# A recommendation tower on eight cores: thirteen whole tables, one of them native, and a first layer in five steps

### What is the reference?

```python
e = jnp.stack([tbl_0[ids[:, 0]], ..., tbl_25[ids[:, 25]]], axis=1)      # 2048 x 26 x 128
combined = jnp.concatenate([e, dense_x[:, None, :]], axis=1)
interact = jnp.einsum('bfd,bgd->bfg', combined, combined)
z = interact[:, triu_i, triu_j]                                         # 351 pairs
h = jnp.concatenate([z, dense_x], axis=1)                               # 479
h = jnp.maximum(h @ W_top1 + b_top1, 0.0)                               # 512
h = jnp.maximum(h @ W_top2 + b_top2, 0.0)                               # 256
y = h @ W_top3
```

### What does the change do?

Thirteen tables are whole, one of them (the seventh) native and twelve split; each is loaded by a DMA of its own, and a low part comes in two pieces only for the first two and the last three tables. 26 gathers are left instead of 28; the padding of `embT` is cleared ahead of them in two instructions, and the dense vector is copied in eight pieces, one behind every third gather. The order of the fills changes, with three gathered groups between and behind the interactions instead of two. High parts are made up to six fills ahead. The first layer has three direct steps instead of four; the rest pairs come in five blocks of 126 rows in all, each with a DMA of its own for each half tile, and `rest` lies in `raw` instead of `emb`.

```diff
-NHOT = 12
+NHOT = 13
-LOADS = [[0], [1], [2, 3, 4], [5, 6, 7], [8, 9], [10, 11]]
+LOADS = [[t] for t in range(NHOT)]
-NATIVE = [0, 1, 2]
-SPLIT = [3, 4, 5, 6, 7, 8, 9, 10, 11]
+NATIVE = [6]
+SPLIT = [t for t in range(NHOT) if t not in NATIVE]
 NHIGH, NLOW = 5, 4
-AHEAD = 4
+AHEAD = 6
-NDIRECT = 4
+NDIRECT = 3
 FIRST_DIRECT = NF + 1 - NQ * NDIRECT
-NREST = FIRST_DIRECT - 1
+REST_A, REST_B = range(0, FIRST_DIRECT - 1), range(1, FIRST_DIRECT)
+REST_BLOCKS = [(range(0, 7), range(7, 15)), (range(0, 6), range(1, 7)), (range(7, 11), range(11, 15)),
+               (range(7, 10), range(8, 11)), (range(11, 14), range(12, 15))]
-PAD_SIZE, DENSE_SIZE = 16, 32
-PIECES = ([("pad", 0, b) for b in range(0, P, PAD_SIZE)] + [("dense", 0, b) for b in range(0, P, DENSE_SIZE)]
-          + [("pad", 1, b) for b in range(0, P, PAD_SIZE)] + [("dense", 1, b) for b in range(0, P, DENSE_SIZE)])
-FIRST_PIECE = 2
+DENSE_SIZE = 32
+PIECES = [(s, b) for s in range(NTILE) for b in range(0, P, DENSE_SIZE)]
+FIRST_PIECE, EVERY = 3, 3
-EARLY = [("O", 0), ("O", 1), ("T", 0, 0), ("O", 2), ("O", 3), ("T", 0, 1), ("O", 4), ("O", 5), ("T", 0, 2),
-         ("O", 6), ("T", 0, 3), ("O", 7), ("O", 8), ("T", 1, 0), ("O", 9), ("T", 1, 1), ("O", 10), ("O", 11)]
-LATE = [("T", 1, 2), ("T", 1, 3)]
+EARLY = [("O", 0), ("O", 1), ("O", 2), ("T", 0, 0), ("O", 3), ("O", 4), ("O", 5), ("T", 0, 1), ("O", 6), ("O", 7),
+         ("O", 8), ("T", 0, 2), ("O", 9), ("T", 0, 3), ("O", 10), ("T", 1, 0), ("O", 11), ("O", 12)]
+LATE = [("T", 1, 1), ("T", 1, 2), ("T", 1, 3)]
...
-        rest = [emb[s][0:NREST, 0:NREST, :] for s in range(NTILE)]
+        rest = [raw[0:len(REST_A), CH0[t]:CH0[t] + len(REST_B), :] for t in REST_TABLES]
...
+        def low_parts(t):
+            half = NCH[t] // 2
+            return [(0, half), (half, NCH[t])] if t < 2 or t >= NHOT - 3 else [(0, NCH[t])]
...
-                    sp.dma_start(z[0:NREST * NREST, REST, part_cols(s, part)], rest[s][:, :, part_cols(0, part)]
-                                 ).then_inc(rest_in[s][part], 16)
+                    for n, (rows, columns) in enumerate(REST_BLOCKS):
+                        sp.dma_start(z[REST_ROW[n]:REST_ROW[n + 1], REST, part_cols(s, part)],
+                                     rest[s][rows[0]:rows[-1] + 1, columns[0] - 1:columns[-1], part_cols(0, part)]
+                                     ).then_inc(rest_in[s][part], 16)
...
+            for s in range(NTILE):
+                nc.gpsimd.memset(embT[:, cols(s), NF + 1:PITCH], 0.0).then_inc(pad_zero, 1)
             pool.wait_ge(clamped, 3)
...
+            rounded = 0
             for j in range(NPAIR_HOT):
                 keep_behind(j)
+                if j > 0 and rounded < PAIR:
+                    make_high(rounded)
+                    rounded += 1
...
+            empty(NEARLY + 1)
             place_dots(0, 0)
-            last = len(FILLS) - 1
-            dve.wait_ge(filled, last + 1)
-            empty_features(nc.vector.tensor_copy, last, emptied_by_vector)
...
             for n in range(NEARLY):
-                if n == 2:
+                if n == 1:
                     pe.wait_ge(behind_ready, NPAIR_HOT)
                 fill(n)
...
             interact(0, 0)
             fill(NEARLY)
+            fill(NEARLY + 1)
             interact(0, 1)
-            fill(NEARLY + 1)
+            fill(NEARLY + 2)
```

More of the change, by code:

```diff
@@ L46 @@
 PAIR = 2
-NPAIR_HOT = NHOT // PAIR
-assert NHOT % PAIR == 0
+NPAIR_HOT = -(-NHOT // PAIR)
 NPLACE = 2
-NATIVE = [0, 1, 2]
-SPLIT = [3, 4, 5, 6, 7, 8, 9, 10, 11]
-assert sorted(NATIVE + SPLIT) == list(range(NHOT))
+NATIVE = [6]
+SPLIT = [t for t in range(NHOT) if t not in NATIVE]
+FIRST_READ = [0, 1, 2]
 NHIGH, NLOW = 5, 4
-AHEAD = 4
+AHEAD = 6
 SPLIT_CH = max(NCH[t] for t in SPLIT)
@@ L73 @@
 assert 2 * DOTS <= SLOT
-NDIRECT = 4
+NDIRECT = 3
 FIRST_DIRECT = NF + 1 - NQ * NDIRECT
-NREST = FIRST_DIRECT - 1
-assert NREST * NREST <= P
+REST_A, REST_B = range(0, FIRST_DIRECT - 1), range(1, FIRST_DIRECT)
+REST_BLOCKS = [(range(0, 7), range(7, 15)), (range(0, 6), range(1, 7)), (range(7, 11), range(11, 15)),
+               (range(7, 10), range(8, 11)), (range(11, 14), range(12, 15))]
+REST_ROW = [sum(len(a) * len(b) for a, b in REST_BLOCKS[:n]) for n in range(len(REST_BLOCKS) + 1)]
+NREST = REST_ROW[-1]
+assert NREST <= P and all(any(a in rows and b in columns for rows, columns in REST_BLOCKS)
+                          for b in REST_B for a in range(b))
 REST, DENSE = NDIRECT, NDIRECT + 1
@@ L87, in direct_feature, with pieces_until @@
     return FIRST_DIRECT + NQ * k + j
-PAD_SIZE, DENSE_SIZE = 16, 32
-PIECES = ([("pad", 0, b) for b in range(0, P, PAD_SIZE)] + [("dense", 0, b) for b in range(0, P, DENSE_SIZE)]
-          + [("pad", 1, b) for b in range(0, P, PAD_SIZE)] + [("dense", 1, b) for b in range(0, P, DENSE_SIZE)])
-FIRST_PIECE = 2
-def pieces_until(kind, s):
-    return sum(1 for k, tile, _ in PIECES if k == kind and tile <= s)
-EARLY = [("O", 0), ("O", 1), ("T", 0, 0), ("O", 2), ("O", 3), ("T", 0, 1), ("O", 4), ("O", 5), ("T", 0, 2),
-         ("O", 6), ("T", 0, 3), ("O", 7), ("O", 8), ("T", 1, 0), ("O", 9), ("T", 1, 1), ("O", 10), ("O", 11)]
-LATE = [("T", 1, 2), ("T", 1, 3)]
+DENSE_SIZE = 32
+PIECES = [(s, b) for s in range(NTILE) for b in range(0, P, DENSE_SIZE)]
+FIRST_PIECE, EVERY = 3, 3
+def pieces_until(s):
+    return sum(1 for tile, _ in PIECES if tile <= s)
+EARLY = [("O", 0), ("O", 1), ("O", 2), ("T", 0, 0), ("O", 3), ("O", 4), ("O", 5), ("T", 0, 1), ("O", 6), ("O", 7),
+         ("O", 8), ("T", 0, 2), ("O", 9), ("T", 0, 3), ("O", 10), ("T", 1, 0), ("O", 11), ("O", 12)]
+LATE = [("T", 1, 1), ("T", 1, 2), ("T", 1, 3)]
 FILLS = EARLY + LATE
@@ L120, in pair_tables @@
 def pair_tables(j):
-    return range(PAIR * j, PAIR * (j + 1))
+    return range(PAIR * j, min(PAIR * (j + 1), NHOT))
 def hot_runs(j):
@@ L150 @@
 W1_TABLES = [3, 4, 5]
-assert NSTEP * H1 == sum(NCH[t] for t in W1_TABLES) * P
+assert NSTEP * H1 <= sum(NCH[t] for t in W1_TABLES) * P
+REST_TABLES = [7, 9]
+assert all(NCH[t] + NCH[t + 1] >= len(REST_B) for t in REST_TABLES)
 SPREAD_PARTS, SPREAD_WIDTH = laid_out(ids=BLK + 2, weights=NHOT * P // 2)
@@ L188, in build @@
                   F32R) for k in range(NPLACE)]
-        rest = [emb[s][0:NREST, 0:NREST, :] for s in range(NTILE)]
+        rest = [raw[0:len(REST_A), CH0[t]:CH0[t] + len(REST_B), :] for t in REST_TABLES]
         early_sb = sb("early_sb", [P, EARLY_WIDTH])
         ident_sb, dense_t = (early_sb[:, EARLY_PARTS[name]] for name in ("ident", "dense_t"))
-        spare = raw[:, 0:CH0[len(NATIVE)], :].rearrange("p c e -> p (c e)")
+        spare = raw[:, 0:CH0[len(FIRST_READ)], :].rearrange("p c e -> p (c e)")
         SPARE_PARTS, spare_width = laid_out(h1=NH1 * BLK, z=DENSE * BLK, h2=NH2 * BLK)
-        assert spare_width <= CH0[len(NATIVE)] * P and NATIVE == LAID[0:len(NATIVE)]
+        assert spare_width <= CH0[len(FIRST_READ)] * P and FIRST_READ == LAID[0:len(FIRST_READ)]
         h1, z, h2 = (spare[:, SPARE_PARTS[name]].rearrange("p (k b) -> p k b", b=BLK) for name in ("h1", "z", "h2"))
@@ L199, in build @@
         w2_sb, w3_sb, b1_sb, b2_sb = (weights_sb[:, WEIGHT_PARTS[name]] for name in ("w2", "w3", "b1", "b2"))
-        w1_sb = raw[:, CH0[W1_TABLES[0]]:CH0[W1_TABLES[-1] + 1], :].rearrange("p c e -> p (c e)").rearrange(
-            "p (k h) -> p k h", h=H1)
+        w1_sb = raw[:, CH0[W1_TABLES[0]]:CH0[W1_TABLES[-1] + 1], :].rearrange("p c e -> p (c e)")[
+            :, 0:NSTEP * H1].rearrange("p (k h) -> p k h", h=H1)
         w2_sb = w2_sb.rearrange("p (m h) -> p m h", h=H2)
@@ L209, in build @@
                     for k in range(NZBANK)] for s in range(NTILE)]
-        spread_bank = bank_of[0] + [bank_of[1][3], bank_of[1][2]]
+        spread_bank = bank_of[0] + [bank_of[1][3], bank_of[1][2], bank_of[1][1]]
         assert NPAIR_HOT <= len(spread_bank)
@@ L279, in low_of, with lows_until @@
             return tab_lo[SPLIT.index(t) % NLOW]
+        def low_parts(t):
+            half = NCH[t] // 2
+            return [(0, half), (half, NCH[t])] if t < 2 or t >= NHOT - 3 else [(0, NCH[t])]
+        def lows_until(t):
+            return sum(len(low_parts(u)) for u in SPLIT if u <= t)
         def wait_buffer(engine, t, buffers):
@@ L307, in _ @@
             sp.dma_start(weights_sb[:], d["weights"]).then_inc(weights_in, 16)
-            sp.wait_ge(table_lo, 2 * (SPLIT.index(W1_TABLES[-1]) + 1))
+            sp.wait_ge(table_lo, lows_until(W1_TABLES[-1]))
             sp.dma_start(w1_sb, d["w1"].rearrange("p (k h) -> p k h", h=H1)).then_inc(w1_in, 16)
@@ L326, in behind_gather @@
             def behind_gather(i):
-                if not 0 <= i - FIRST_PIECE < len(PIECES):
+                n, others = divmod(i - FIRST_PIECE, EVERY)
+                if others or not 0 <= n < len(PIECES):
                     return
[L329 to L344, removed]
+                s, b = PIECES[n]
+                if i == FIRST_PIECE:
+                    pool.wait_ge(early_in, 16)
```

(73 more changed lines are left out.)

### What did one profiled run look like?

One profiled execution on the slowest core, in us unless ns is written; L12 is line 12 of the kernel. 1 busy time (PEld: TensorE's weight loads), 2 busy tenths in 40 slices (PEclk: granted clock), 3 DMA queues, 4 the chain that ended last, 5 costly groups with the idle time before them and its releaser, 6 DMA issues.

```text
span 77.1 us, 1651 instructions; the slowest of 8 cores (75.2 to 77.1 us)
## 1 busy us (share of the span) xinstructions
PE 64.2 (83%) x644; PEld 58.4 (76%) x644; DVE 45.4 (59%) x126; ACT 38.6 (50%) x82; POOL 38.2 (50%) x56
## 2 busy tenths in 40 slices
PE   0019299999999999778998998859699999999990
PEld 0006077888889999677997897849499999999960
DVE  1064995060699799999999930009799971011130
ACT  3307700530693698993579631107999981110211
POOL 1037888877888887888888887720000000000000
PEclk9999999999999999999999999999999999999999
DMA  1799989999999999995111111210001000000000
GB/s 24 223 285 312 288 298 322 306 287 331 336 332 319 328 325 297 396 342 204 47 34 34 43 34 34 55 47 13 0 13 22 13 13 0 0 9 0 0 0 1
DMA packets 2840, 11.49 MB, mean 149 GB/s; under 512 B 1188, under 2 KB 1317, under 8 KB 2193
## 3 DMA queue, kind: packets, MB, share of 16 engines
q1 hardware_dynamic: 1882, 9.38, 37.9%
q0 software_dynamic: 896, 1.84, 8.6%
q10 hardware_dynamic: 55, 0.18, 1.0%
HBM read 11.29 MB, written 0.00 MB: 146 GB/s over the span
## 4 chain that ended last, share of the span: by engine, by line
PE 77%; issue 7%; DVE 5%; DMA 4%; ACT 3%
PE dots L533 18%; PE dots L539 12%; PE dots L541 11%; PE dots L552 11%; PE dots L563 9%; PE dots L545 5%; PE dots L571 5%; DMA ids_lim<-ids_cold 4%; DVE hot L461 4%; PE dots L561 3%; PE dots L566 2%; ACT embT L393 2%; PE dots L577 1%; PE dots L511 1%; ACT behind L382 1%
## 5 line engine op out<-in xcount | busy, mean ns | idle before, releaser
L349 POOL DMA_INDIRECT emb<-tbl,ids_ok x28 | 30.2, 1080 | 11.9 <-DVE ids_ok L447 4.6
L461 DVE TENSOR_SCALAR hot<-behind 128x512 fp32r<-128x512 f16 (+1 forms) x54 | 19.5, 433 | 5.0 <-PE dots L533 3.2
L539 PE MATMUL dots<-hot,tab_hi 128*128 128x256 f32 x82 | 20.6, 291 | 0.5 <-issue 0.5
L541 PE MATMUL dots<-hot,tab_lo 128*128 128x256 f32 x82 | 19.9, 282 | 0.0
L539 PEld LDWEIGHTS dots<-hot,tab_hi 128*128 128x128 f32 x82 | 15.6, 191 | 0.9 <-issue 0.9
L541 PEld LDWEIGHTS dots<-hot,tab_lo 128*128 128x128 f32 x82 | 15.7, 191 | 0.0
L533 PE MATMUL dots<-hot,raw 128*128 128x256 f32 x48 | 13.7, 452 | 1.5 <-DVE hot L461 1.5
L471 DVE TENSOR_TENSOR tab_lo<-raw,tab_hi 128x640 fp32r<-128x640 f32 (+1 forms) x18 | 12.6, 758 | 2.8 <-ACT tab_hi L388 2.8
L533 PEld LDWEIGHTS dots<-hot,raw 128*128 128x128 f32 x48 | 10.9, 232 | 4.0 <-DVE hot L461 2.0
L393 ACT COPY embT<-dots 128x256 f32<-128x256 f32 x12 | 7.6, 633 | 11.9 <-PE dots L541 5.5
L388 ACT CAST tab_hi<-raw 128x1280 fp32r<-128x1280 f32 (+1 forms) x9 | 10.8, 1200 | 5.2 <-DMA raw<-hot_tables 5.2
(11 more groups left out here) (31 smaller groups left out, 45.1 us busy)
## 6 DMA issues: line engine op xcount, KB each, us to landing
raw<-hot_tables SPq DMA_DIRECT2D x2, 1280.0 KB
raw<-hot_tables SPq DMA_DIRECT2D x1, 1664.0 KB
raw<-hot_tables SPq DMA_DIRECT2D x1, 1536.0 KB, 11.7
raw<-w SPq DMA_DIRECT2D x1, 1536.0 KB
raw<-hot_tables SPq DMA_DIRECT2D x2, 512.0 KB, 4.1
weights_sb<-weights SPq DMA_DIRECT2D x1, 516.0 KB
emb<-tbl,ids_ok POOLq DMA_INDIRECT x28
early_sb<-early SPq DMA_DIRECT2D x1, 192.0 KB
```

Of the source, the lines that this page charges most:

```text
L349: nc.gpsimd.indirect_dma_start(emb[s][:, n, :], None, cold_tables[n], bass.IndirectOffsetOnAxis(ids_ok[:, s, n:n + 1], 0),).then_inc(gathe ...
L461: last = nc.vector.tensor_scalar(hot[j % NPLACE][:, BLK * at:BLK * (at + len(ts))].rearrange("p (t b) -> p t b", b=BLK), behind[:, ts[0]:t ...
L539: nc.tensor.matmul(bank[:, 0:BLK], high_of(t)[:, c, :], hot_chunk(t, c), start=(c == 0), stop=False)
L541: last = nc.tensor.matmul(bank[:, 0:BLK], low_of(t)[:, c, :], hot_chunk(t, c), start=False, stop=(c == NCH[t] - 1))
```

### How long did it take before?

| | before |
|---|---|
| time, median of 3 runs | 79.78 us (79.44 to 80.06) |
| time of the profiled execution | 79.27 us |
| its span on the slowest core (others from 75.2) | 77.1 us |
| TensorE matmul busy | 64.2 us (83%) |
| VectorE busy | 45.4 us (59%) |
| ScalarE busy | 38.6 us (50%) |
| GpSimd busy | 38.2 us (50%) |
| DMA | 11.49 MB, 2840 packets |

### Faster or slower?

Slower: a run takes 2.2% more time than it did.

| | before | changed |
|---|---|---|
| time, comparison | 79.6 us | ratio 1.022, 95% interval 1.015 to 1.028 |
| time of the profiled execution | 79.27 us | 81.19 us |
| its span on the slowest core | 77.1 us | 79.4 us |
| TensorE matmul busy | 64.2 us | 61.5 us |
| VectorE busy | 45.4 us | 51.4 us |

The kernel is 2.2% slower. Of four executions of the changed kernel two were disturbed (one core ran much longer than the others), so the comparison rests on the other two, 81.19 and 81.41 us; the times of the experiments, some of them single, are of undisturbed executions too unless another is named.

What follows compares the result with a forecast made beforehand. The prediction took TensorE and VectorE in turn to bound the kernel up to the end of the fills. Its sum was 79.8 - 0.6 (fills) - 1.8 (direct step) + 0.7 (copy wait) = 78.1 us, range 76.5 to 82.0 us.

Steps and rivals of the forecast that it cites:

- the wait for the small copies: First layer's rest step: 20 small copies at 0.45 us each on the queue, first group waiting some 0.7 us.
- The way to the other side: Rest-pair copies: each keeps 0.78 us, queue held to 70 us, kernel takes 84 us; slower by over 1% 0.26.
- The first layer's saving: First layer, behind the fills: one of four direct steps dropped, 0.22 us in each of eight groups, 1.8 us.
- The fills: Table fills: VectorE ends near 46.3 us, TensorE half a table behind at 47.5 us, 0.4 to 0.6 us earlier.
- VectorE's added work: During the fills: low parts of four more tables and ten half-width comparisons add some 7.8 us to VectorE.

### Why was the prediction wrong?

It forecast 78.1 us; the time came out near 81.3 us, 2.2% above the kernel before. The step that failed is the wait for the small copies, a term of the sum that was put at a tenth of its size.

- **The small copies: the step that failed.** The prediction took 0.45 us of SyncE's queue for each of the 20 copies and a wait of 0.7 us in all. The trace of the changed kernel has 0.77 us (median of 20, none below 0.67), the same as one copy of 100 rows took before. Twenty of them held the queue from 51.7 to 67.9 us, and the last landed at 68.9, 1.75 us after its issue began. TensorE stood still for 3.2 us before the first tile's rest step and 1.7 us before the second tile's, and ran part of the time between at half clock. Without waits the first layer would have ended near 56.6 + 8 x 1.12 = 65.6 us; it ended at 72.8. That is 7.2 us where 0.7 were set. **This is the main cause of the result**: issuing eight of the 20 copies from GpSimd instead, through its own queue, and nothing else, brought the time to 76.79 us, 0.967 of the kernel before (0.960 to 0.974). In that run the copies of a half tile took SyncE's queue 2.3 us, which is what the prediction had assumed, and TensorE waited 0.78 us before the first rest step and 0.28 before the fifth. So the first tile's wait was reckoned rightly from a price that was wrong, and the second tile's small one was left out.
- **Why 0.45 was a poor guess.** The only copies of this kind in the profile of before took 0.768 to 0.953 us. The prediction took 0.45 us for a smaller one, which no row supported. With each copy cut to the first row of its block a copy still took 0.68 us, and with half as many copies of double width 0.765: the time goes with the number of copies. The way to the other side that the prediction named, the full 0.78 us for each copy and 84 us in all, was the right mechanism. Its 84 us were too high, mainly since everything ahead of the copies came 2.6 us earlier (51.7 instead of 54.3 us).
- **The first layer's saving.** 0.22 us for each of eight groups was right: a group takes 1.12 us instead of 1.34 us at full clock. But the step left out is what made the five blocks of pairs necessary. With the copies spread over two queues the kernel still took as long as without this part (76.79 and 76.66 us). With the first layer put back as it was, four copies and six steps, the rest of the change took 76.66 us in one execution, 2.8 us below the kernel before; and that layer's part alone, put into the kernel before, made it 85.8 us (one execution).
- **The fills.** The forecast was a gain of 0.4 to 0.6 us, VectorE without a gap until 46.3 us and TensorE half a table behind. VectorE had no gap, and ended at 43.94 us; TensorE was a whole table behind it (2.4 us instead of 1.2), and the last whole table was filled at 46.34 us instead of 47.91. The direction was right and the gain three times as large, in part by two errors that work against each other: VectorE's added work was put at 7.8 us and its busy time grew by 6.0 us. Of the difference 1.25 us is a low part that the sum counted though its table, the seventh, had become native.
- **The interactions** were taken to stay as they were. They and the fills among them took 10.3 us instead of 11.6. Some 0.5 us of this is a part of the change for which the prediction had no term: a matmul of the interactions gives 59 rows instead of 64, and 64 of them took 1.94 us instead of 2.08, 128 of them 3.67 instead of 3.94. The rest is on three cores: in the kernel before the first 64 matmuls took 2.8 to 3.3 us with gaps on cores 1 to 3, up to the next transposes, and 2.0 on the other five. With the first layer's part alone, so with the old fills, three cores had such gaps again; with the new fills no core of any run had them. What these gaps wait for wasn't tested.
- **The clock.** The prediction had nothing on it. In the changed kernel TensorE idled for 3.2 us before the first rest step, and its granted clock then stood at 0.50 (1.2 GHz) from 61.9 to 65.1 us, with the rest step at 61.0; this hid behind the later copies. With waits of 0.78 and 0.28 us, eight copies on GpSimd, it stayed at 1.00. With ten copies of double width it did not hide: after 2.3 us of idling the groups of the first tile took up to 2.5 us instead of 1.12, and the kernel 80.15 us (79.43 in another execution) where 78.0 were expected from the queue alone.

The Trainium skill ("DMA: Bandwidth & Descriptors", Issuing engines are not separate DMA queues) says that DMAs started by different engines run on the same 16 DMA engines, that starting them from several engines saves only the time it takes to initiate them, and that this time "is usually small relative to the DMA itself". Which DMA engines the copies ran on isn't shown by these runs. The second agrees: the DMA engines were only 4% busy in the first layer, and spreading the issues brought 81.3 down to 76.8 us. The last doesn't hold for copies as small as these: 0.77 us of the 1.75 us from the start of the last copy's issue to its landing were the issue, and while landings overlap with later issues, the issues add up.

### What carries over to other kernels?

Count small DMAs on the critical path by their number and not by their bytes: take the nearest issue row of the same kind as the price of each until a trace shows less, multiply, and lay the queue's end against the moment at which the consumer needs the last one. A matmul step saved (1.8 us here) is dearly bought with four more copies in each of four rounds (12 us of queue), and even with a second queue for eight of the 20 it was not worth more than it cost. Where such copies can't be merged, spread them over queues whose engines have nothing to do, and look at the granted clock behind each wait that is left, since the matmuls after it may run at half speed, as they did here after 2.3 and 3.2 us of idling.

### What did the runs show of the hardware?

- A copy from `raw` or `emb` to `raw` took SyncE's queue 0.60 to 0.96 us, hardly depending on its rows (medians of 0.68 us for 3 to 8 rows, 0.77 for 9 to 56, 0.78 for 100) and not on its width (64 or 128 samples). The load of 1.5 MB of weights took the same queue 0.33 us in the kernel before, and that of the 28 KB of ids 0.42: its bytes don't set how long a DMA holds the queue.
- GpSimd issued the copies of 9 rows in 0.565 us each (median), where SyncE took 0.73 to 0.77 us for the same copies in the changed kernel. The Trainium skill ("DMA: Bandwidth & Descriptors", Issuing engine by pattern) calls the path of SyncE and ScalarE generally the faster one. For the time that the issuing engine is held, the measurement says the opposite here. From issue to landing there was little between them: a median of 1.7 us for GpSimd's eight, and 1.75 to 1.84 us for three copies of SyncE.
- After TensorE had idled for 2.3 us its groups took up to 2.50 instead of 1.12 us at a granted clock of 0.50 on the slowest core (a mean of 0.62 from 58 to 67 us there and on one more core, 0.81 on the other six). The same idle stretch does not always bring this: with copies cut to one source row all eight cores idled for 2.3 us before the first rest step, and two of them stayed at 1.00 (also after a second wait of 2.5 us). In the changed kernel a wait of 1.70 us, and with two queues waits of 0.78 and 0.28 us, left the clock at 1.00.
